# An expert stage of 71 tiles in place of 72

## The chip, the core and the metric

One core of a Trainium2 chip runs the whole program. The metric is the device time of one execution in microseconds (us), the median of several runs. TensorE multiplies matrices, DVE (VectorE) and ScalarE (ACT) do the element-wise work, GpSimd (POOL) issues the indirect transfers, SyncE (SP) the plain loads.

## What is computed

A "macaron" layer on x of 16 x 256 tokens with 256 features, float32:

```
x = x + 0.5 * moe(layernorm(x))
x = x + attention(layernorm(x))        # 16 heads of 128, causal, over 256 positions
x = x + 0.5 * moe(layernorm(x))        # the same weights as the first

moe(h): logits = h @ router_w.T        # 8 experts
        the two best experts of each token, their softmax weights scaled to sum 1
        out = sum over the two of weight * (silu(gate) * up) @ down.T,
              gate, up = split(h @ gate_up.T)   # 176 wide each
```

With two experts to a token, 4096 tokens make 8192 rows, spread over eight experts by the data.

## The kernel before, in words

Matrix products that need float32 accuracy are split into a high and a low part and done as three matmuls (`three`, lines 475 to 479). The 4096 tokens are 8 groups (G) of 512. Attention runs over these groups, head by head, and keeps TensorE busy.

Each of the two expert stages (`ffn_tiles(f)`, f = 0 before the attention, f = 1 after it) works on tiles of 128 rows, each belonging to one expert. Routing scatters each token's normalised row to its expert's region, a list of tiles (row and weight address of each) is computed on the chip, and the stage then runs MT tiles in order, unrolled in the program, with all indices i known and the addresses read from the list. Tiles beyond the last needed one point at a spare region of zeros. MT is 72 here: the number of tiles that 8192 rows can need, rounded up to a multiple of UNROLL = 4, since both the buffers (i % 4, or i % 2) and the list reads go by fours.

A tile passes through the engines in a pipeline. For tile i:

- SP loads its rows (`load_rows`, f = 0 line 410, f = 1 line 415), TensorE transposes them (`turn`, L527), ScalarE copies the high part (`rows_hi`), DVE makes the low part (`rows_lo`, L1209).
- TensorE multiplies by gate and up (`gate_up`), ScalarE takes a tanh (`tanh`, L810), DVE finishes the product (`hidden`, L1215 and L1217).
- TensorE transposes the hidden rows (`turn_hidden`, L557), ScalarE copies the high part (`hidden_hi`), DVE makes the low part (`hidden_lo`, L1221).
- TensorE multiplies by down (`down`), ScalarE copies the result out (`result`). All of ScalarE's copies have line 759.

The order on each engine is written out by hand. In iteration i TensorE does `turn(i+1)`, `gate_up(i)`, `turn_hidden(i-1)`, `down(i-2)`, ScalarE `rows_hi(i+1)`, `tanh(i)`, `hidden_hi(i-1)`, `result(i-2)`, DVE `rows_lo(i+1)`, `hidden(i)`, `hidden_lo(i-1)`. Behind the loop stand the rest of the last two tiles. Side jobs hang on fixed values of i.

In the first stage ScalarE stores results in pairs of tiles to y_rows (`store`, L831), the store of tiles i-4 and i-3 in an even iteration i; the result of an even tile waits until the store from its buffer pair has landed (L823). GpSimd later gathers the rows from there for each group. Behind the stage come the split of the first attention rows (`x_split`) and, on SP, the loads of seven blocks of attention weights, which wait for the last down product (L455).

In the second stage GpSimd scatters each result to its tokens in y_tokens (`tokens_out`, L1541). ScalarE loads a group's tokens back (`load_tokens(g)`, L839), once as many tiles are stored as the group can need: `enough(g)`, which for the last group is 71 tiles with MT = 72. Those loads sit at i = 45, 46, 54, ..., 70 (TOKENS_AT) and the stores of finished groups (`store_out`, L843) at i = 54, ..., 70 (OUT_AT); behind the loop ScalarE does `store_out(5)`, `load_tokens(7)`, `store_out(6)`, `store_out(7)`. DVE adds a group's tokens into the residual, one tile of additions (`add_tile`, L1271) per iteration from i = 49 (ADD_AT), and the rest behind the loop, the last group in `add_last`.

Of the kernel before, what the change touches and what calls it, by code (L numbers as in the profile page):

```python
# [31 lines left out]
I32 = mybir.dt.int32  # L32

P = 128
# [17 lines left out]
REGION = B * S + P  # L52
SPARE = E * REGION
UNROLL = 4
MT = -(-((TOPK * B * S + E * (P - 1)) // P) // UNROLL) * UNROLL
FIRST = (24, 32)
LEVELS = G + 1
TO_TILE = 1.5 * 2 ** 23 * P
# [105 lines left out]
def macaron(nc, x, ffn_w, qk_w, vo_w, router_w, ident_c, rank_c, mask_c, iota_c, out):  # L164
    with ExitStack() as ctx:
        def sb(name, shape, dt):
            return ctx.enter_context(nc.sbuf_tensor(name, shape, dt))
# [52 lines left out]
        taken = sb("taken", [P, E], F32)  # L220
        spans_first = sb("spans_first", [P, 3 * (E * spans(0) + 1)], F32)
        list_i = sb("list_i", [P, 2, 2], I32)
        tab_row = sb("tab_row", [P, MT], I32)
        tab_w = sb("tab_w", [P, MT], I32)
        tab_end = sb("tab_end", [P, E], I32)
        trash = sb("trash", [P, 8], F32)
        target = sb("target", [P, 8], U32)
# [137 lines left out]
        def _(sp):  # L365
# [17 lines left out]
            def tile_list(f, ph):  # L383

                sp.wait_ge(list_step, list_at(f, ph) + list_steps(f, ph))
                i0, n = ph * FIRST[f], (FIRST[f], MT - FIRST[f])[ph]
                for c, tab in enumerate((tab_row, tab_w)):
                    sp.dma_start(tab[0:1, i0:i0 + n], list_i[0:n, ph, c:c + 1]).then_inc(s_list, 16)

# [82 lines left out]
        def _(pe):  # L472
# [78 lines left out]
            def turn_hidden(f, i, u):  # L551
                n = f * MT + i
                pe.wait_ge(h_done, n + 1)
                if not early(n, 1):
                    pe.wait_ge(hlo_done, n)
                for c in range(2):
                    last = nc.tensor.transpose(ht_ps[0:HC, c * P:(c + 1) * P], hid[u][:, c * HC:(c + 1) * HC], ident[:])  # L557
                last.then_inc(ht_done, 1)

            def down(f, i, u, at):  # L560
                n = f * MT + i
                pe.wait_ge(hlo_done, n + 1)
                if not early(n, 2):
                    pe.wait_ge(y_done, n - 1)
                for c in range(2):
                    w = [wall[j][0:HC, bass.ds(at + KT * UP_COLS + c * D, D)] for j in range(2)]
                    a = [th[u % 2][j][:, c * P:(c + 1) * P] for j in range(2)]
                    last = three(dn_ps[u % 2][:, 0:D], a[0], a[1], w[0], w[1], c == 0, c == 1)
                last.then_inc(down_done, 1)
# [16 lines left out]
            def ffn_tiles(f):  # L586
                pe.wait_ge(split_lo, E + f * (VO_CHUNKS + E))
                pe.wait_ge(s_list, 32 * (2 * f + 1))
                at = weights_of(f, 0)
                turn(f, 0, 0)  # L590
                for i in range(MT):
                    u = i % UNROLL
                    if i + 1 < MT:
                        turn(f, i + 1, (u + 1) % UNROLL)
                    gate_up(f, i, u, at[i])
                    if u == 1 and i + 3 < MT:
                        at += weights_of(f, i + 3)
                    if i >= 1:
                        turn_hidden(f, i - 1, (u - 1) % UNROLL)
                    if f == 1 and i == 3:  # L600
                        pe.wait_ge(wo_added, 2 * NH * G)
                    if i >= 2:
                        down(f, i - 2, (u - 2) % UNROLL, at[i - 2])
                    if f == 0 and i == 61:
                        ln_transpose(la_pair(0), first_at[0:2], (logits_done, RB * RP))
                    if f == 0 and i == 63:
                        ln_transpose(la_pair(0) + 1, first_at[2:4])
                    if f == 1:
                        last_route(i)
                turn_hidden(f, MT - 1, UNROLL - 1)  # L610
                down(f, MT - 2, UNROLL - 2, at[MT - 2])
                down(f, MT - 1, UNROLL - 1, at[MT - 1])


            def project(done, ps, w, h, freed, H):
# [142 lines left out]
        def _(act):  # L758
# [14 lines left out]
            def split_vo_first():  # L773
                act.wait_ge(s_raw_vo[0], 16)
                copy(wall[0][:, VO_AT:VO_AT + VO_CHUNK], raw_first).then_inc(split_hi, 1)

            def xnt_copy(q, half, *used):

                act.wait_ge(xnt_ps_done, q + 1)
                for u in used:  # L780
                    act.wait_ge(*u)
                copy(xnt[:, :, half * 256:(half + 1) * 256], ln_ps[:].rearrange("p (k t) -> p k t", k=KT)).then_inc(xnt_done, 1)
# [29 lines left out]
            def hidden_hi(f, i, u):  # L812
                n = f * MT + i
                act.wait_ge(ht_done, n + 1)
                if not early(n, 2):
                    act.wait_ge(down_done, n - 1)
                copy(th[u % 2][0], ht_ps[0:HC, 0:D]).then_inc(hhi_done, 1)

            def result(f, i, u):
                n = f * MT + i  # L820
                act.wait_ge(down_done, n + 1)
                if f == 0 and i >= UNROLL and u % 2 == 0:
                    act.wait_ge(s_y[u // 2], 16 * (i // UNROLL))  # L823
                if f == 1 and i >= UNROLL:
                    act.wait_ge(s_tokens[u], 16 * (i // UNROLL))
                copy(y_sb[u], dn_ps[u % 2][:, 0:D]).then_inc(y_done, 1)

            def store(f, i, u):

                act.wait_ge(y_done, f * MT + i + 2)  # L830
                act.dma_start(y_rows[i * P:(i + 2) * P, :].rearrange("(t p) d -> p t d", p=P), y_pair[u // 2]).then_inc(s_y[u // 2], 16)  # L831
# [24 lines left out]
            def ffn_tiles(f):  # L856
                rows_hi(f, 0, 0)
                for i in range(MT):
                    u = i % UNROLL
                    if i + 1 < MT:  # L860
                        rows_hi(f, i + 1, (u + 1) % UNROLL)
                    if f == 0 and u % 2 == 0 and i >= UNROLL:
                        store(f, i - 4, (u - 4) % UNROLL)
                    tanh(f, i, u)
                    if i >= 1:
                        hidden_hi(f, i - 1, (u - 1) % UNROLL)
                    if i >= 2:
                        result(f, i - 2, (u - 2) % UNROLL)
                    if f == 1:
                        last_route(i)  # L870
                        if i in TOKENS_AT:
                            load_tokens(TOKENS_AT.index(i))
                        if i in OUT_AT:
                            store_out(OUT_AT.index(i))
                    if f == 0 and i in (61, 63):
                        xnt_copy(la_pair(0) + (i - 61) // 2, (i - 61) // 2, (logits_done, RB * RP))
                hidden_hi(f, MT - 1, UNROLL - 1)
                if f == 0:
                    store(f, MT - 4, 0)
                result(f, MT - 2, UNROLL - 2)  # L880
                result(f, MT - 1, UNROLL - 1)
                if f == 0:
                    store(f, MT - 2, 2)
                else:
                    for g in range(len(OUT_AT), G):
                        store_out(g)
                        if len(TOKENS_AT) <= g + 2 < G:
                            load_tokens(g + 2)
# [84 lines left out]
        def _(dve):  # L973
# [266 lines left out]
            def ffn_tiles(f):  # L1240
                rows_lo(f, 0, 0)
                for i in range(MT):
                    u = i % UNROLL
                    if i + 1 < MT:
                        rows_lo(f, i + 1, (u + 1) % UNROLL)
                    hidden(f, i, u)
                    if i >= 1:
                        hidden_lo(f, i - 1, (u - 1) % UNROLL)
                    if f == 0 and i in (1, 3, 5):
                        (list_need, list_prefix, list_out)[i // 2](0, 1)  # L1250
                    if f == 0 and i == 8:
                        rows_find(0, 0)
                    if f == 0 and i == 9:
                        rows_out(0, 0)
                    if f == 0 and i in FIRST_ADDS:
                        add_tile(0, FIRST_ADDS.index(i), True)
                    if f == 0 and i == 53:
                        ln_stats(la_pair(0), TILES, 0, (add_step, 2 * TILES))
                    if f == 0 and i == 57:
                        ln_norm(la_pair(0), la_call(0), 2, 0, first_at)  # L1260
                    if f == 1:
                        target_of(i, u)
                        last_route(i)
                    if f == 1 and i >= ADD_AT:
                        add_tile((i - ADD_AT) // TILES, (i - ADD_AT) % TILES)
                hidden_lo(f, MT - 1, UNROLL - 1)


            def add_rows(g, t, c, got):
# [392 lines left out]
```

## Time and profile before

| | |
|---|---|
| median of 3 runs | 1645.05 us (1644.09, 1645.05, 1647.97) |
| the profiled execution | 1646.89 us |
| its span, first to last instruction | 1644.7 us |
| mean granted TensorE clock | 0.988 |
| first expert stage, first product to last result | from about 87 to 250 us |
| attention | from about 252 to 1450 us |
| second expert stage | from about 1454 us to the end |

Times in rows are microseconds from the start of the span. A timeline row gives start, length, engine (with q: issued by that engine's queue), line, operation, what is written and read, shape, and in brackets the idle time before it and what ended it. A row of the chain gives start, length and what the end of the kernel was waiting for. A row of the windows gives each engine's busy time and instruction count in a stretch, the granted clock, the busy share of the DMA engines and GB/s.

### The profile page before, as it was taken

The page shows a single profiled execution, that of the slowest core. Times are in us where ns is not written, and L with a number is a line of the kernel's source. Part 1 is how long each engine was busy: PE and PEld are TensorE (multiplying, and loading weights), DVE is VectorE, ACT ScalarE, POOL GpSimd, SP SyncE. Part 2 cuts the span into 40 slices and gives each one's busy share as a digit, 9 for nine tenths or more (in the row PEclk, how much of TensorE's full clock was granted, in tenths as well). Part 3 has the DMA queues.
Part 4 walks back from the last instruction along what each step waited for, and adds up shares of the span by engine and source line. Part 5 has one row for each costly group of instructions (what it writes and reads, how often), then busy time and mean ns, then how long its engine had stood idle before and what let it go on. Part 6 is the DMA issues. An engine that isn't in the chain of part 4 may idle for free.

```text
span 1644.7 us, 32634 instructions
## 1 busy us (share of the span) xinstructions
PE 1551.2 (94%) x10304; PEld 1421.3 (86%) x10304; DVE 1028.5 (63%) x3547; ACT 776.2 (47%) x2213; POOL 572.6 (35%) x852
## 2 busy tenths in 40 slices
PE   5489998999999999999999999999999999979995
PEld 5479997988999899899989998998999898878995
DVE  6766764565565556565655656565565556667787
ACT  1345554545444444544444444444444445445553
POOL 2766101322333333433333243323333221325442
PEclk9999999999999999999999999999999999989998
DMA  6294532000000000000000000000000011125477
GB/s 248 99 305 142 152 116 106 24 1 2 14 14 14 14 20 8 27 11 17 11 17 16 12 20 11 24 4 23 14 14 14 29 35 43 54 75 156 129 238 230
DMA packets 70878, 102.95 MB, mean 63 GB/s; under 512 B 9148, under 2 KB 58172, under 8 KB 70716
## 3 DMA queue, kind: packets, MB, share of 16 engines
q1 hardware_dynamic: 35580, 44.16, 8.9%
q0 software_dynamic: 12672, 34.69, 6.1%
q10 hardware_dynamic: 22464, 22.02, 4.1%
q8 instruction: 91, 1.49, 0.4%
q14 instruction: 71, 0.58, 0.1%
HBM read 58.56 MB, written 42.28 MB: 61 GB/s over the span
## 4 chain that ended last, share of the span: by engine, by line
PE 80%; DVE 7%; issue 6%; POOL 3%; ACT 2%; DMA 2%; SPq 0%; DVEq 0%; POOLq 0%; ACTq 0%
PE bank L477 17%; PE bank L478 17%; PE bank L479 17%; PE bank L642 6%; PE bank L660 6%; PE bank L649 5%; PE bank L641 3%; PE bank L661 3%; POOL y_tokens L1541 2%; PE bank L500 1%; PE bank L527 1%; PE bank L490 1%; PE bank L557 1%; ACT area L895 1%; DVE wall_lo L986 1%
## 5 line engine op out<-in xcount | busy, mean ns | idle before, releaser
L1549 POOL TENSOR_TENSOR area<-area,rsum 128x128 f32<-128x128 f32 (+1 forms) x512 | 248.0, 504 | 796.2 <-DVE rsum L1336 793.2
L759 ACT ACTIVATE area<-bank 128x512 f32<-128x512 f32 (+1 forms) x528 | 283.3, 538 | 418.0 <-PE bank L479 232.8
L477 PE MATMUL bank<-wall_hi,xhi 128*128 128x256 f32 (+2 forms) x1088 | 355.8, 327 | 9.5 <-DVE xlo L1209 8.2
L895 ACT ACTIVATE area<-area,nmax 128x128 f32<-128x128 f32 (+1 forms) x512 | 228.3, 447 | 258.8 <-DVE nmax L1330 258.5
L1342 DVE COPY area<-bank 128x384 f32<-128x384 f32 x256 | 142.5, 557 | 307.9 <-PE bank L649 307.2
L478 PE MATMUL bank<-wall_lo,xhi 128*128 128x256 f32 (+2 forms) x1088 | 321.3, 295 | 0.0
L479 PE MATMUL bank<-wall_hi,xlo 128*128 128x256 f32 (+2 forms) x1088 | 318.3, 293 | 0.0
L1330 DVE CUSTOM_DVE_ANT_0 area<-bank,causal 128x128 f32<-128x128 f32 (+1 forms) x512 | 162.7, 355 | 104.3 <-PE bank L642 99.2
L477 PEld LDWEIGHTS bank<-wall_hi,xhi 128*128 128x128 f32 (+1 forms) x1088 | 206.0, 189 | 19.9 <-issue 17.7
L477 PE MATMUL bank<-xhi,wall_hi 128*128 128x512 f32 x512 | 213.6, 417 | 2.5 <-DVE xlo L1313 2.5
L478 PEld LDWEIGHTS bank<-wall_lo,xhi 128*128 128x128 f32 (+1 forms) x1088 | 208.3, 191 | 0.2
L479 PEld LDWEIGHTS bank<-wall_hi,xlo 128*128 128x128 f32 (+1 forms) x1088 | 206.9, 190 | 0.0
L479 PE MATMUL bank<-xhi,wall_lo 128*128 128x512 f32 x512 | 203.1, 397 | 0.0
L478 PE MATMUL bank<-xlo,wall_hi 128*128 128x512 f32 x512 | 201.6, 394 | 0.0
L477 PE MATMUL bank<-wall_hi 128*128 128x256 f32 x512 | 191.4, 374 | 8.5 <-DVE wall_lo L1367 7.6
L1347 DVE TENSOR_TENSOR resid<-bank,resid 128x512 f32<-128x512 f32 x256 | 175.6, 686 | 4.0 <-PE bank L479 3.8
L660 PE MATMUL bank<-area 128*128 128x256 f32 x512 | 153.7, 381 | 6.6 <-DVE area L1342 6.4
L642 PE MATMUL bank<-area 128*128 128x256 f32 x512 | 153.4, 381 | 0.0
L479 PE MATMUL bank<-wall_hi,wall_lo 128*128 128x256 f32 x512 | 144.1, 281 | 0.0
L478 PE MATMUL bank<-wall_lo,wall_hi 128*128 128x256 f32 x512 | 144.0, 281 | 0.0
L649 PE MATMUL bank<-ident,area 128*128 128x128 f32 x768 | 126.4, 274 | 2.9 <-POOL area L1549 2.9
L759 ACT ACTIVATE xhi<-bank 128x256 fp32r<-128x256 f32 (+1 forms) x288 | 109.5, 381 | 35.8 <-PE bank L527 27.1
(162 smaller groups left out, 2839.0 us busy)
## 6 DMA issues: line engine op xcount, KB each, us to landing
lo_plain<-ffn_w_dram SPq DMA_DIRECT2D x16, 608.0 KB, 7.7
lo_plain<-x_carry SPq DMA_DIRECT2D x72, 129.0 KB
area<-x_slots SPq DMA_DIRECT2D x72, 128.0 KB, 2.2
y_rows<-area ACTq DMA_DIRECT2D x36, 256.0 KB
resid<-x_dram SPq DMA_DIRECT2D x8, 512.0 KB, 7.5
lo_plain<-qk_w_dram SPq DMA_DIRECT2D x8, 512.0 KB, 6.1
hi_plain<-y_tokens ACTq DMA_DIRECT2D x8, 512.0 KB, 5.4
lo_plain<-y_tokens ACTq DMA_DIRECT2D x8, 512.0 KB, 4.5
```

The costliest lines, as they stand in the source:

```text
L477: mm(out_, a_hi, b_hi, start=start, stop=False, **kw)
L478: mm(out_, a_hi, b_lo, start=False, stop=False, **kw)
L479: return mm(out_, a_lo, b_hi, start=False, stop=stop, **kw)
L642: mm(s_ps[:, P:3 * P], q_sb[:, o + P:o + S], k_sb[:, o:o + S], start=True, stop=True).then_inc(s_done, 1)
L649: last = nc.tensor.transpose(pt_ps[:, i * P:(i + 1) * P], prob[b][:, i * P:(i + 1) * P], ident[:])
L660: mm(z_ps[:, b * S:(b + 1) * S], v[:, cs:cs + DH], pt_sb[:, 0:S], start=True, stop=False)
L759: copy = lambda o, i: nc.scalar.activation(o, i, ACT.Copy)
L895: nc.scalar.activation(prob[b][:, cs], prob[b][:, cs], ACT.Exp, bias=nmax[:, b, i:i + 1], scale=-1.0, accum_out=psum_e[:, b, i:i + 1]).the ...
L1330: v.tensor_tensor_reduce(out=prob[b][:, cs], in0=s_ps[:, cs], in1=causal[:, ms], scale=-1.0 / DH ** 0.5, scalar=3e38, op0=ALU.add, op1=ALU ...
L1342: v.tensor_copy(pt_sb, pt_ps[:, 0:3 * P]).then_inc(pt_out, 1)
L1347: v.tensor_tensor(r, wo_ps[:], r, ALU.add).then_inc(wo_added, 1)
L1549: p.tensor_tensor(prob[b][:, cs], prob[b][:, cs], rsum[:, b, i:i + 1].to_broadcast([P, w]), ALU.mult).then_inc(norm_done, 1)
```

## The change

MT becomes 64 + 7 = 71, the most tiles that 8192 rows of eight experts can need. The list in SBUF keeps 72 entries (LISTED), so that it is still read by fours. Both stages run 71 tiles. The buffers of the last two tiles follow their numbers in place of being 2 and 3. In the first stage, ScalarE's stores at the end are regrouped: tiles 68 and 69 as a pair behind the result of 69, and the last tile alone (`store_last`). All that is written in terms of MT follows, among it the additions left over for behind the loop in the second stage.

```diff
-MT = -(-((TOPK * B * S + E * (P - 1)) // P) // UNROLL) * UNROLL
+MT = TOPK * B * S // P + E - 1
+LISTED = -(-MT // UNROLL) * UNROLL
...
-        tab_row = sb("tab_row", [P, MT], I32)
-        tab_w = sb("tab_w", [P, MT], I32)
+        tab_row = sb("tab_row", [P, LISTED], I32)
+        tab_w = sb("tab_w", [P, LISTED], I32)
...
-                i0, n = ph * FIRST[f], (FIRST[f], MT - FIRST[f])[ph]
+                i0, n = ph * FIRST[f], (FIRST[f], LISTED - FIRST[f])[ph]
...
-                turn_hidden(f, MT - 1, UNROLL - 1)
-                down(f, MT - 2, UNROLL - 2, at[MT - 2])
-                down(f, MT - 1, UNROLL - 1, at[MT - 1])
+                turn_hidden(f, MT - 1, (MT - 1) % UNROLL)
+                down(f, MT - 2, (MT - 2) % UNROLL, at[MT - 2])
+                down(f, MT - 1, (MT - 1) % UNROLL, at[MT - 1])
...
+            def store_last():
+
+                act.wait_ge(y_done, MT)
+                act.dma_start(y_rows[(MT - 1) * P:MT * P, :], y_sb[(MT - 1) % UNROLL]).then_inc(s_y[(MT - 1) % UNROLL // 2], 16)
...
-                hidden_hi(f, MT - 1, UNROLL - 1)
+                hidden_hi(f, MT - 1, (MT - 1) % UNROLL)
+                result(f, MT - 2, (MT - 2) % UNROLL)
                 if f == 0:
-                    store(f, MT - 4, 0)
-                result(f, MT - 2, UNROLL - 2)
-                result(f, MT - 1, UNROLL - 1)
+                    store(f, MT - 3, (MT - 3) % UNROLL)
+                result(f, MT - 1, (MT - 1) % UNROLL)
                 if f == 0:
-                    store(f, MT - 2, 2)
+                    store_last()
...
-                hidden_lo(f, MT - 1, UNROLL - 1)
+                hidden_lo(f, MT - 1, (MT - 1) % UNROLL)
```

## Rows read from the trace of the kernel before

**Rows 1.** The page: busy time of the engines, and shares of the closing chain.

```profile
PE 1551.2 (94%) x10304; PEld 1421.3 (86%) x10304; DVE 1028.5 (63%) x3547; ACT 776.2 (47%) x2213; POOL 572.6 (35%) x852
...
PE 80%; DVE 7%; issue 6%; POOL 3%; ACT 2%; DMA 2%; SPq 0%; DVEq 0%; POOLq 0%; ACTq 0%
```

**Rows 2.** Timeline of ScalarE at the end of the first expert stage.

```profile
241.61 0.32 ACT L810 ACTIVATE area<-bank 128x176 f32<-128x176 f32 x1 [0.53 <-PE bank L479]
...
242.96 0.37 ACTq L831 DMA_DIRECT2D y_rows<-area  x1
243.73 0.32 ACT L810 ACTIVATE area<-bank 128x176 f32<-128x176 f32 x1 [0.53 <-PE bank L479]
...
248.44 0.38 ACT L759 ACTIVATE area<-bank 128x256 f32<-128x256 f32 x1 [0.45 <-PE bank L479]
```

**Rows 3.** The closing chain from the last result of the first stage.

```profile
249.58 0.39 ACT area L759
249.99 0.42 ACTq L831
...
250.51 0.64 ACT xhi L759
```

**Rows 4.** ScalarE's stores of line 831: count, duration (ns) and time to landing.

```profile
L831 ACTq DMA_DIRECT2D y_rows<-area x36: 366/391/417, 96.6 to 250.0; - x36
...
DMA to landing us min/median/max: 2.7/2.8/4.3
```

**Rows 5.** Timeline of ScalarE at the end of the second stage.

```profile
1620.92 0.32 ACT L810 ACTIVATE area<-bank 128x176 f32<-128x176 f32 x1 [0.84 <-PE bank L479]
...
1623.34 0.32 ACT L810 ACTIVATE area<-bank 128x176 f32<-128x176 f32 x1 [0.83 <-PE bank L479]
...
1624.43 0.93 ACTq L839 DMA_DIRECT2D hi_plain<-y_tokens  x2
1625.40 0.52 ACTq L843 DMA_DIRECT2D out_dram<-resid  x1
1626.02 0.32 ACT L810 ACTIVATE area<-bank 128x176 f32<-128x176 f32 x1 [1.36 <-PE bank L557]
...
1627.98 0.38 ACT L759 ACTIVATE xhi<-bank 88x256 fp32r<-88x256 f32 x1 [0.90 <-PE bank L557]
1628.78 0.38 ACT L759 ACTIVATE area<-bank 128x256 f32<-128x256 f32 x1 [0.42 <-PE bank L479]
1630.26 0.39 ACT L759 ACTIVATE area<-bank 128x256 f32<-128x256 f32 x1 [1.09 <-PE bank L479]
```

**Rows 6.** Timelines of TensorE and DVE in the same stretch.

```profile
1625.57 0.38 PE L557 MATMUL bank<-ident,area 128*88 128x128 f32 x2
...
1625.35 1.10 DVE L1271 SCALAR_TENSOR_TENSOR resid<-lo_plain,weight,resid 128x256 f32<-128x256 f32 x2
...
1630.32 1.12 DVE L1271 SCALAR_TENSOR_TENSOR resid<-hi_plain,weight,resid 128x256 f32<-128x256 f32 x2 [0.41 <-DMA hi_plain<-y_tokens]
```

**Rows 7.** The closing chain from the scatter of tile 70.

```profile
1629.44 3.15 DMA y_tokens<-area,target
...
1632.73 4.92 DMA lo_plain<-y_tokens
...
1637.82 1.69 DVE resid L1271 x4
```

**Rows 8.** Windows of 10 us: busy time of each engine, granted clock, DMA.

```profile
250.00:260.00 10.00, 7.99 (x31) 6.71 (x32) 2.75 (x6) 3.89 (x6) 0.00 (x0) 0.66 0.96 355
...
1430.00:1440.00 10.00, 7.50 (x40) 6.29 (x38) 5.55 (x23) 3.54 (x11) 3.11 (x6) 0.83 0.40 138
...
1450.00:1460.00 10.00, 5.33 (x20) 4.59 (x20) 5.32 (x10) 1.47 (x4) 0.00 (x0) 0.50 0.00 0
```

**Rows 9.** The same view, the last 2 us of TensorE's work.

```profile
1628.00:1630.00 2.00, 1.72 (x12) 1.45 (x11) 1.69 (x4) 0.75 (x2) 1.01 (x2) 0.90 1.05 348
```

## The prediction

> **What bounds the kernel now.** I read the page's shares first, then the chain of work that ended last, then the engines' timelines at the two places where an expert stage ends, because only those can change. TensorE is busy for 94% of the span and holds 80% of the chain; DVE, next, holds 7% [rows 1]. So a tile of TensorE work that is taken out of the middle of a steady stretch comes off the end of the kernel nearly whole, while one taken out of a stretch that another engine ends does not. The two expert stages differ in just this. In the first, the tanh of one tile follows that of the tile before by 243.73 - 241.61 = 2.12 us, each of them released by TensorE [rows 2]. Near the end of the second the step is 1623.34 - 1620.92 = 2.42 us, and the kernel then ends in a chain of transfers: the scatter of a tile's rows to tokens (3.15 us), the load of the last group's tokens (4.92 us), DVE's additions [rows 7], the store of the output. The end there hangs on one tile's result, not on how long TensorE is busy.
>
> **The first stage: one tile less.** Tile 71 goes, and with it on each engine one copy of the same sequence; tiles 0 to 69 keep every instruction and every side job (all of these have fixed tile numbers of at most 63, except the load of the first attention weights, which moves from tile 69 to 68 and is wanted only after the stage). Tile 70 becomes the last and does what 71 did, one step earlier: 2.12 us [rows 2]. What ended the stage moves with it: the last result (249.58), the issue of its store on ScalarE (249.99, 0.42 us), and the split of the first attention rows (250.51) [rows 3]. The seven weight loads wait for the last down product and so move with it too.
>
> Three details could take something of it.
> (a) The store of tiles 68 and 69 now stands behind the result of 69, in place of ahead of the result of 70. In the old frame that result runs from 248.44 to 248.82 [rows 2]; the store's issue, 0.37 to 0.42 us [rows 4], fits before the next result at 249.58 with some 0.3 us to spare, as that one waits for TensorE. Cost 0, or 0.42 us if the cover were gone.
> (b) The last store writes one tile (128 KB) in place of two. The issue of two took 0.366 to 0.417 us [rows 4]; a single tile I take as the same. The first to wait for its landing is GpSimd's first work of the attention, behind TensorE's first projections, scores and their softmax.
> (c) A wait that was early becomes the last one: the result of an even tile waits until the store from the same buffer has landed. For the result of 70 that store is issued at 242.96 [rows 2], and stays there, since it waits for results 66 and 67 only. It landed in 2.7 to 4.3 us elsewhere, 2.8 at the median [rows 4], so at 245.8 and at worst at 247.3. The result now wants to run at 249.58 - 2.12 = 247.46. It is covered at the worst by 0.2 us. Cost 0; at a landing of 5 us it would be 0.3 us, and all that is behind it late by as much.
> So the first stage gives 2.12 us, with 1.4 and 2.2 as its ends (all three details against it; a little off the last issue). The attention behind it is TensorE work, released by the end of the stage alone, and starts that much earlier.
>
> **The second stage: no step, only the end of the pipe.** The load of the last group's tokens waits for 71 tiles (the code's `enough(7)` is 64 + 7), so the 72nd was never on the closing chain: that chain begins with the scatter of tile 70, at 1629.44 [rows 7]. What tile 71 cost was its place ahead of tile 70's last parts: gate and up of 71 ran before the transpose and the down product of 70. I go through tile 70 anew, in the old frame (up to its own gate and up nothing changes).
> Transposing its hidden rows took TensorE from 1625.57 to 1625.95 behind tile 71's products [rows 6]; without them it is no later. Its copy on ScalarE is late for another reason: in the iteration of tile 70 ScalarE issues the load of group 6's tokens and the store of group 4's output, from 1624.43 to 1625.92, and its next instruction ran at 1626.02 [rows 5]. In the kernel before that was the tanh of tile 71, and the cost fell on a tile that did not count. Now it is the copy of tile 70 that starts there. DVE is free by then: it has one pair of instructions less and ends its additions of this tile no later than 1626.45 [rows 6]. From the copy on I take what the last tile took before: from its copy at 1627.98 to its result at 1630.26 is 2.28 us [rows 5], which gives 1626.02 + 2.28 = 1628.30. Tile 70's result was at 1628.78, so 0.48 us are gained. With a full clock the down product is shorter: the granted clock averages 0.90 over 1628 to 1630 us, 0.4 us at half speed, which is worth up to 0.2 us [rows 9]. I take 0.6 us.
>
> Behind it nothing else may be late. One more addition falls behind the loop (22 as well as 23): two tiles at 1.10 us [rows 6] after DVE's low part of tile 70, so near 1629.0, and the last load, which also waits for them through ScalarE's order, wants them only when tile 70's scatter has landed, near 1632. Group 6's additions wait for a load issued at the same place as before and begin at 1630.32 [rows 6]; four tiles take about 4.2 us and end near 1634.5, before the last tokens land near 1637. So DVE hides them; if it did not, 1.10 us would be the price of the extra tile. The scatter of tile 71 leaves the queues, and the store of group 5 goes out some 1.2 us earlier: both can move the 3.15 and the 4.92 us, and I allow 0.5 us to either side for it. So the second stage gives 0.6 us, with 0 and 1.2 as ends.
>
> **The sum.** 2.12 + 0.6 = 2.7 us, with ends of 1.4 and 3.4. The profiled execution took 1646.89 us, 2.19 us over its span, and comes to 1644.2. It lies 1.84 us over the median of the three runs (1645.05, from 1644.09 to 1647.97); off the median the sum gives 1642.3 us. That is 0.16%, and a measurement of this kernel can tell about 0.3% (4.9 us) from no change.
>
> **The clock at the seams.** At the end of the first stage TensorE idles and its clock falls to 1.2 GHz. Of 250 to 260 us the mean is 0.66, so it ran for 6.8 us at half; TensorE was busy for some 5 of them, which cost 2.5 us [rows 8]. The entry into the second stage has the same, with 0.50 over ten whole microseconds. The shortest such stretch of the run lies in 1430 to 1440, where a mean of 0.83 makes 3.4 us. If work begins 2.1 us earlier and the fall or the rise do not move with it, the loss changes by a part of such a stretch. The Trainium skill, "TensorE: Matmul & The Clock Gate", part 1 (The HAM clock gate), says that the window by which activity is judged is free-running and doesn't start afresh with the kernel, and that the penalty therefore varies from run to run. By that rule no shift at the seams would belong to the change: it would be scatter in both kernels, as the 3.9 us between three runs of the kernel before suggest without proving it.
>
> **Rivals.**
> 1. The end of the second stage gives a full step of 2.42 us. The pace of rows 5 speaks for it; against it the closing chain starts at tile 70, which keeps its start, and ScalarE's issues in that iteration. 2.12 + 2.42 = 4.5: 1640.5 us.
> 2. The end gives nothing: the scatter of tile 70 comes earlier into the load of group 6 (issued at 1624.43, in use at 1630.32) and lands when it did. The transfers overlap already, which speaks for it; against it, the bytes of tile 71 are gone. 2.1 us: 1642.9 us.
> 3. The fall of the clock at the head of the attention goes away: 2.5 us more, 1639.8 us. TensorE's gap there stays as long as it was, which speaks against it.
> 4. Slower than before: the clock comes back later at both seams, by a stretch of 3.4 us each. Work at half clock loses half of that: 1.7 us twice, 3.4 in all, and 1642.3 + 3.4 = 1645.7 us, 0.7 over the median. It decides from 5.4 us more of half clock in busy time. For it: the clock at both seams hangs on where the gaps fall. Against it: the gaps keep their length, and nothing says that both get worse.
> That 71 tiles do not do the same work is no rival: 8192 rows in eight blocks of 128-row tiles need at most 64 + 7.
>
> **Chances and range.** The forecast 0.60; rival 1 0.10; rival 2 0.12; rival 3 0.08; rival 4 0.10. The range runs from 1639.3, past rivals 1 and 3, to 1645.6, near rival 4 and with the scatter of a median of a few runs. Faster by over 0.3% (under 1640.1) needs rival 3, or rival 1 with a little luck: 0.09. Slower by over 0.3% (over 1650) needs more than rival 4: 0.03. The rest, 0.88, is within 0.3%.
>
> **What the profile after would show.** Right: the last tile's result of the first stage near 247.5, the attention's instructions all some 2.1 us earlier with the same gaps, the copy of tile 70's hidden rows in the second stage right behind the two issues of ScalarE, its result about 2.3 us later, and a closing chain of the same lengths from scatter to last store. Wrong: ScalarE waiting for a store's landing ahead of the first stage's last result; a step of 2.4 at the end; other lengths of the low clock at the seams than those of rows 8; or, for the whole view, attention heads that do not start earlier.

## The result, and the profile after

The changed kernel takes 1643.46 us (median of 16 runs, 1640.88 to 1647.32), the kernel before in the same comparison 1645.7 us (16 runs, 1642.5 to 1647.97). The medians differ by 2.2 us; the ratio as estimated from all these runs is 0.9984, 95% interval 0.9977 to 0.9991, that is 2.6 us less, between 1.5 and 3.8. A repeat gave 0.9984 too (0.9975 to 0.9993). Forecast were 1642.3 us and 0.16%. The forecast of the whole was right; of its two terms one was not, and the two profiles show that already.

First the end of the first expert stage: ScalarE's timeline of the changed kernel, which answers to [rows 2, 3] (the tanh is now line 816, a pair's store 837, the last tile's store 781).

```profile
237.77 0.32 ACT L816 ACTIVATE area<-bank 128x176 f32<-128x176 f32 x1 [0.53 <-PE bank L480]
...
239.89 0.32 ACT L816 ACTIVATE area<-bank 128x176 f32<-128x176 f32 x1 [0.53 <-PE bank L480]
...
241.23 0.37 ACTq L837 DMA_DIRECT2D y_rows<-area  x1
241.78 0.32 ACT L816 ACTIVATE area<-bank 128x176 f32<-128x176 f32 x1 [0.58 <-PE bank L480]
...
244.97 0.37 ACTq L837 DMA_DIRECT2D y_rows<-area  x1
245.73 0.38 ACT L760 ACTIVATE area<-bank 128x256 f32<-128x256 f32 x1 [0.79 <-PE bank L480]
246.14 0.35 ACTq L781 DMA_DIRECT2D y_rows<-area  x1
246.59 1.15 ACT L760 ACTIVATE xhi<-xnt 128x512 fp32r<-128x512 f32 x2 [0.48 <-ACT area L760]
```

The tanh rows are those of tiles 68, 69 and 70. The store of tiles 68 and 69 (244.97) ends before the last result begins, and what ended ScalarE's 0.79 us without work ahead of that result (245.73) was TensorE, not the landing of the store issued at 241.23. From the tanh of tile 68 to the first split copy it takes 8.82 us, against 11.02 before (tile 68's tanh, at 239.49, stands one step of 2.12 us ahead of the first of rows 2; the copy is at 250.51). A step and a little more is gone: 2.20 us.

Then the end of the second stage, ScalarE again, which answers to [rows 5].

```profile
1615.30 0.32 ACT L816 ACTIVATE area<-bank 128x176 f32<-128x176 f32 x1 [0.83 <-PE bank L480]
...
1617.73 0.32 ACT L816 ACTIVATE area<-bank 128x176 f32<-128x176 f32 x1 [1.07 <-PE bank L480]
...
1618.83 0.93 ACTq L845 DMA_DIRECT2D hi_plain<-y_tokens  x2
1619.80 0.52 ACTq L849 DMA_DIRECT2D out_dram<-resid  x1
1620.41 0.38 ACT L760 ACTIVATE xhi<-bank 88x256 fp32r<-88x256 f32 x1 [1.36 <-PE bank L558]
...
1622.40 0.38 ACT L760 ACTIVATE area<-bank 128x256 f32<-128x256 f32 x1 [1.21 <-PE bank L480]
1623.33 0.38 ACTq L849 DMA_DIRECT2D out_dram<-resid  x1
```

The copy of tile 70's hidden rows starts right behind the two transfers that ScalarE issues, as forecast, and the result of tile 70 comes 4.67 us behind its tanh, against 5.44 in rows 5 (1628.78 - 1623.34): 0.77 us earlier. But look at the closing chain of the changed kernel, against [rows 7].

```profile
1623.06 5.14 DMA y_tokens<-area,target
...
1628.34 4.24 DMA lo_plain<-y_tokens
...
1632.74 1.68 DVE resid L1277 x4
```

The scatter of tile 70 takes 5.14 us to land in place of 3.15, the load behind it 4.24 in place of 4.92. The two together take 1.3 us more. From the tanh of tile 70 to the end of the span it is 21.87 us; it was 21.34. The second stage has not become shorter at its end but longer.

The profiled executions differ by 5.1 us of span (1644.7 and 1639.6), about twice the difference of the medians. Cut at the three points used above (tile 68 of the first stage, the split copy, tile 70 of the second) that is: 1.72 us up to tile 68 of the first stage, 2.20 in the closing of the first stage, 1.69 in the stretch from the split copy to tile 70 of the second, and -0.53 behind. The first and the third hold no instruction that was changed. The windows of the changed kernel show part of the third, against [rows 8].

```profile
240.00:250.00 10.00, 6.77 (x40) 5.72 (x39) 4.95 (x10) 5.10 (x12) 0.00 (x0) 0.90 0.47 149
250.00:260.00 10.00, 9.93 (x56) 8.54 (x54) 3.34 (x13) 4.45 (x10) 0.98 (x2) 0.93 0.70 283
```

At the head of the attention the mean clock is 0.90 and 0.93 over 20 us, 3.4 us at half speed; before, it was 6.8 us [rows 8].

### The profile page after: what moved, and what is told of

The parts are those of the page before. It is cut to its first block, busy times and chain, and to the rows that moved or that the text cites. A ratio compares the mean times of both kernels' runs of the same rounds, so it can differ in the third digit from the quotient of the medians.

```text
span 1639.6 us, 32513 instructions
## 1 busy us (share of the span) xinstructions
PE 1544.1 (94%) x10272; PEld 1415.4 (86%) x10272; DVE 1026.1 (63%) x3538; ACT 773.8 (47%) x2205; POOL 572.8 (35%) x851
## 4 chain that ended last, share of the span: by engine, by line
PE 80%; DVE 7%; issue 5%; ACT 3%; POOL 3%; DMA 1%; DVEq 0%; SPq 0%; ACTq 0%; POOLq 0%
PE bank L478 17%; PE bank L479 17%; PE bank L480 17%; PE bank L643 6%; PE bank L661 6%; PE bank L650 5%; PE bank L642 3%; PE bank L662 3%; PE bank L501 1%; POOL y_tokens L1547 1%; PE bank L528 1%; PE bank L558 1%; PE bank L491 1%; ACT area L901 1%; DVE wall_lo L992 1%
## 5 line engine op out<-in xcount | busy, mean ns | idle before, releaser
L760 ACT ACTIVATE xhi<-bank 88x256 fp32r<-88x256 f32 (+1 forms) x284 | 108.1, 381 | 35.2 <-PE bank L528 24.8
```

What stands on the lines that cost most here:

```text
L760: copy = lambda o, i: nc.scalar.activation(o, i, ACT.Copy)
```

## The experiments

The question was what the second stage gives, and why its scatter lands later. The measure that decides is the profile's own: *closing 1*, from the tanh of tile 68 of the first stage to the split copy; *closing 2*, from the tanh of tile 68 of the second stage to the end of the span; *result*, from that tanh to the result of tile 70; *landing*, from the start of tile 70's scatter to the issue of the last load, which waits for it; *load*, from that issue to DVE's first addition. All in us, each worked out from the timelines of one profile; ratios are to the kernel before.

| kernel | tiles | closing 1 | result | landing | load | closing 2 | ratio (95% interval) |
|---|---|---|---|---|---|---|---|
| before | 72, 72 | 11.02 | 10.30 | 3.29 | 5.09 | 26.20 | |
| stage0 | 71, 72 | 8.81 | 10.31 | 3.24 | 4.77 | 25.84 | 0.9976 (0.9967 to 0.9985) |
| stage0_again | 71, 72 | 8.82 | 10.30 | 3.24 | 4.86 | 25.93 | 0.9974 (0.9964 to 0.9985) |
| after | 71, 71 | 8.82 | 9.52 | 5.28 | 4.40 | 26.72 | 0.9984 (0.9977 to 0.9991) |
| after, repeat | 71, 71 | 8.82 | 9.50 | 5.34 | 4.21 | 26.58 | 0.9984 (0.9975 to 0.9993) |
| stage1 | 72, 71 | 11.04 | 9.52 | 5.41 | 4.26 | 26.70 | 1.0006 (0.9997 to 1.0014) |
| late_out | 71, 71 | 8.82 | 9.53 | 4.00 | 4.24 | 25.30 | 0.9982 (0.9973 to 0.9991) |
| before_late | 72, 72 | 11.03 | 10.30 | 3.25 | 4.00 | 25.07 | 0.9998 (0.9988 to 1.0008) |
| out4_end | 71, 71 | 8.82 | 9.21 | 3.91 | 4.12 | 24.76 | 0.9971 (0.9956 to 0.9985) |
| load69 | 71, 71 | 8.84 | 9.12 | 3.73 | 4.14 | 24.61 | 0.9968 (0.9958 to 0.9979) |
| at69 | 71, 71 | 8.83 | 9.75 | 3.34 | 4.23 | 24.84 | 0.9961 (0.9947 to 0.9974) |
| both | 71, 71 | 8.82 | 9.17 | 2.65 | 4.20 | 23.63 | 0.9956 (0.9943 to 0.9970) |
| both_again | 71, 71 | 8.82 | 9.81 | 2.55 | 4.20 | 24.08 | 0.9961 (0.9948 to 0.9974) |
| before_both | 72, 72 | 11.03 | 10.36 | 2.56 | 4.11 | 24.55 | 0.9993 (0.9983 to 1.0003) |

**The change again, and its halves.** The repeat changes nothing. For the halves MT became a pair, one count for each stage, (71, 72) in stage0 and (72, 71) in stage1, and each use of it takes its stage's count:

```diff
-MT = TOPK * B * S // P + E - 1
+MTS = (71, 72)
```

> The changed kernel once more, for a second profile. From the tanh of tile 68 to the first split copy of the attention (closing of the first stage): 8.8 us, against 11.0 in the kernel before, by every theory. From the tanh of tile 70 in the second stage to the end of the span it was 21.9 us in the first profile, against 21.4 before. Theory 'collision' (the scatter of tile 70 now runs beside the store of group 5's output, which is issued 0.3 us behind it in place of 0.8, and lands in 5.1 us in place of 3.2): the landing is again over 4.5 us and the stretch at least 21.4 us. Theory 'scatter of runs' (the 5.1 us was chance): the landing is near 3.2 us and the stretch near 20.6 us. Time 0 to 4 us under the kernel before.

> Only the first expert stage runs 71 tiles, the second 72. Closing of the first stage 8.8 us, of the second as before: landing of tile 70's scatter near 3.2 us, 21.4 us from the tanh of tile 70 to the end. All theories: 2.1 us off the kernel before, which is the whole gain of the change if the collision takes away what the second stage gives, and three quarters of it if not.

> Only the second expert stage runs 71 tiles, the first 72. Closing of the first stage 11.0 us as before. Theory 'collision': the result of tile 70 comes 0.5 to 0.8 us earlier, its scatter lands in over 4.5 us, and the closing takes 21.4 to 22 us: no gain, or half a microsecond lost. Theory 'scatter of runs': 20.6 to 20.8 us, 0.6 us gained. In the timing both lie within 0.1% of the kernel before; the profile decides.

> 71 tiles in the first stage alone, once more: the timing gave 0.24% off the kernel before, with an interval from 0.15 to 0.33%, where its profile's stretches make 2.2 us (0.13%). If the excess is scatter (the start of the program and the low clock at the seams), the closing of the first stage is again 8.8 us and the ratio nearer to 0.9987. If the first stage really gives 4 us, the ratio is again under 0.998.

The chain of the repeat, and behind it that of the kernel with 71 tiles in the first stage alone:

```profile
1623.35 5.21 DMA y_tokens<-area,target
...
1628.69 4.04 DMA lo_plain<-y_tokens
```

```profile
1626.09 3.10 DMA y_tokens<-area,target
...
1629.33 4.60 DMA lo_plain<-y_tokens
```

The late landing is no chance: with the transfers in their old order, all three profiles with 71 tiles in the second stage have it (5.28 to 5.41 us) and all three with 72 do not (3.24 to 3.29). So the second stage alone gives nothing (ratio 1.0006) and the first stage gives the whole, as the theory of a collision said. The first stage's timing, 0.24 and 0.26%, is 4.0 and 4.3 us, more than the 2.2 of its closing, and the second run did not bring it nearer to 0.9987. That excess is taken up below.

**One store out of the way.** The last load of tokens goes ahead of the store of group 5's output, in the changed kernel (late_out) and in the kernel before (before_late):

```diff
-                    for g in range(len(OUT_AT), G):
-                        store_out(g)
-                        if len(TOKENS_AT) <= g + 2 < G:
-                            load_tokens(g + 2)
+                    load_tokens(G - 1)
+                    for g in range(len(OUT_AT), G):
+                        store_out(g)
```

> The changed kernel with the last load of tokens issued ahead of the store of group 5's output in place of behind it, so that this store no longer runs beside the scatter of tile 70. Theory 'collision': the scatter lands in 3.5 us or less, 1.5 us or more sooner, and the closing of the second stage falls from 21.9 to near 20.3 us if the last load does not suffer; if the store then slows the load by its own 512 KB (1.3 us at the 390 GB/s seen there), only 0.3 us are left. Theory 'scatter of runs': landing and closing as in the repeat of the changed kernel within 0.5 us.

> The kernel before (72 tiles in both stages) with the last load of tokens issued ahead of the store of group 5's output. There the store came 0.8 us behind the scatter of tile 70, which landed in 3.15 us. From the tanh of tile 70 to the end it took 21.3 us (21.0 in the kernel with 71 tiles in the first stage alone). Theory 'the gap decides' (a store 0.8 us behind leaves the scatter alone, one 0.3 us behind does not): landing 3.0 to 3.2 us and closing 21.0 to 21.4 us, so that against 20.4 us for the changed kernel with the same order the tile is worth 0.6 to 0.9 us, as forecast. Theory 'the order is worth the same in both': the closing falls by 1.4 us here too, to 19.9 us, and the tile is worth nothing even without the collision.

The chain of late_out, then that of before_late:

```profile
1625.22 3.86 DMA y_tokens<-area,target
...
1629.22 4.08 DMA lo_plain<-y_tokens
```

```profile
1626.73 3.11 DMA y_tokens<-area,target
...
1629.98 3.84 DMA lo_plain<-y_tokens
```

In the changed kernel the scatter lands 1.3 us sooner and the load does not suffer (closing 2 falls by 1.3 to 1.4 us). In the kernel before the landing stays, as the theory of the gap said, yet the closing falls by 0.8 to 1.1 us, since there the load gains. So with this store away the two kernels stand at 25.30 and 25.07, and tile 72 is still worth nothing: the store of group 5 is part of the cause and not all of it.

**The transfers ahead of the scatter.** At tile 70 ScalarE issues the load of group 6 (1 MB) and the store of group 4 (0.5 MB). In at69 both are issued at tile 69, in load69 the load alone; in out4_end the store of group 4 goes behind the last load; both is at69 with the order of late_out; before_both is the same in the kernel before. The edit of at69, of which load69 has the first line alone; in out4_end OUT_AT ends with 66, and behind the loop stand store_out(5), load_tokens(7), store_out(4), (6) and (7):

```diff
-TOKENS_AT = (45, 46, 54, 58, 62, 66, 70)
-OUT_AT = (54, 58, 62, 66, 70)
+TOKENS_AT = (45, 46, 54, 58, 62, 66, 69)
+OUT_AT = (54, 58, 62, 66, 69)
```

> The changed kernel with the load of group 6's tokens and the store of group 4's output issued by ScalarE in the iteration of tile 69 in place of 70, so that they don't stand ahead of the copy of tile 70's hidden rows. Theory 'ScalarE's issues hold up tile 70' (as the prediction has it): the result of tile 70 comes 4.2 us behind its tanh, in place of 4.7; the issues now cost 0.3 to 0.5 us in the step from tile 69 to 70, and from the tanh of tile 68 to the end it takes 26.3 to 26.7 us, against 26.7. The traffic of the load and of the store is then 2 us older when the scatter goes out: by the theory 'collision' in its wider form (any traffic beside the scatter slows it, not the store of group 5 alone) the landing falls under 5 us and the stretch to some 25.5 us.

> The changed kernel with only the load of group 6's tokens (1 MB) issued at tile 69; the store of group 4's output (0.5 MB) stays at tile 70 and that of group 5 ahead of the last load. Theory 'all traffic ahead of and beside the scatter counts by its bytes': the load is over 2.4 us earlier, so the landing of tile 70's scatter falls from 5.2 us to between 3.2 (all moved) and 4 us, and the stretch from the tanh of tile 68 to the end from 26.7 to 25.0 to 25.5 us. If the store of group 4 alone were the cause: landing still 5 us.

> The changed kernel with only the store of group 4's output (0.5 MB) moved, from tile 70 to behind the last load of tokens. By bytes it should do what moving the store of group 5 (0.5 MB too) did: landing 3.8 to 4.0 us in place of 5.2, closing from the tanh of tile 70 near 20.4 us in place of 21.8. If only the store issued beside the scatter mattered: landing 5 us, closing 21.5 us or more. The copy of tile 70's hidden rows comes some 0.5 us earlier, as ScalarE issues one transfer less ahead of it.

> Both moves: the last load ahead of the store of group 5, and ScalarE's other two transfers a tile earlier. With the store alone moved it took 25.3 us from the tanh of tile 68 to the end, and the scatter landed in 3.9 us. Theory 'collision' in its wider form: landing 3.2 us or less, 24.6 us. Narrow form: landing 3.9 us, 25.0 to 25.3 us. Time 2 to 5 us under the kernel before.

> The changed kernel with both moves once more: the timing gave 0.44% off the kernel before from few runs, where the profile's stretches make 2.2 us of the first stage and 2.5 to 3 us of the closing, 0.3%. Expected: ratio 0.9960 to 0.9975, landing near 2.5 us and 23.6 us from the tanh of tile 68 to the end again.

> The kernel before (72 tiles in both stages) with both moves: the last load of tokens ahead of the store of group 5, and the load of group 6 and the store of group 4 issued at tile 69. Against the changed kernel with both moves, which took 23.6 us from the tanh of tile 68 to the end. Theory 'the 72nd tile's place is worth 0.6 to 0.8 us, and traffic took it away': 24.2 to 24.5 us here. Theory 'it is worth nothing in any order': 23.5 to 23.8 us. Time, by the first, 2.8 us over the changed kernel with both moves (2.2 of the first stage and 0.6), by the second 2.2.

In at69 the store of group 5 goes out 0.25 us ahead of the scatter (ScalarE's timeline), and still the scatter lands in 3.21 us (the chain):

```profile
1624.12 0.38 ACTq L849 DMA_DIRECT2D out_dram<-resid  x1
```

```profile
1624.37 3.21 DMA y_tokens<-area,target
```

The narrow theory, by which the store's distance behind the scatter decides, falls with that. By these runs what counts is how much other traffic the DMA engines still have: taking away 0.5 MB of either store gives 3.77 to 3.86 us, the load a tile earlier 3.7 (by the table's measure), load and store a tile earlier 3.21, and with all three out of the way, in both:

```profile
1623.31 2.50 DMA y_tokens<-area,target
...
1625.96 4.03 DMA lo_plain<-y_tokens
```

The DMA queues show in what way. In the changed kernel GpSimd issues the scatters of tiles 68, 69 and 70 here (its timeline):

```profile
1619.33 1.08 POOL L1547 DMA_INDIRECT y_tokens<-area,target  x1 [1.42 <-ACT area L760]
1621.47 1.02 POOL L1547 DMA_INDIRECT y_tokens<-area,target  x1 [1.06 <-ACT area L760]
1623.06 1.08 POOL L1547 DMA_INDIRECT y_tokens<-area,target  x1 [0.57 <-ACT area L760]
```

What passed on the queues (packets, MB, share of 16 engines; q10 carries ScalarE's transfers, q0 the scatters; a queue without a row moved nothing), from 1619.4 to 1622.8 us and then from 1623 to 1628.3 us:

```profile
q10 hardware_dynamic: 708, 0.71, 72.9%
...
q10 hardware_dynamic: 1339, 1.32, 71.9%
q0 software_dynamic: 144, 0.39, 18.5%
```

The same in the kernel before, where these scatters are issued at 1624.93, 1627.36 and 1629.44, from 1625 to 1628.4 us and then from 1628.4 to 1632.7 us:

```profile
q10 hardware_dynamic: 739, 0.74, 71.4%
...
q10 hardware_dynamic: 1191, 1.19, 81.7%
q0 software_dynamic: 144, 0.39, 23.3%
```

In both kernels no scatter moves a byte for 3.4 us behind the issue of tile 68's, while 0.71 and 0.74 MB of the load of group 6 and the store of group 4 pass; then three scatters go (0.39 MB is three times 128 KB). In the changed kernel two of the three tiles' bytes had passed by 1626.4 us, so the 5.14 us of tile 70's landing are in the main a wait behind other transfers, those of its own queue among them. Counted from the issue of group 6's load to that of the last load, which waits for the scatter, it is 8.23 to 8.30 us in five profiles: before, stage0 and its repeat, before_late, and also late_out, though there the scatter goes out 4.2 us behind the load of group 6 and in the others 5.0. In the three profiles with 71 tiles in the second stage and the old order it is 9.51 to 9.63 us; in these the store of group 5 goes out 4.5 us behind that load, in the three with 72 tiles and the old order 5.7 to 5.9 us. Of the 2.1 us by which the landing grew, some 0.75 (4.00 in late_out against 3.25 in before_late) are thus the earlier scatter's wait for the same transfers, and 1.3 the store of group 5. Why the packets of the one queue wait while those of the other pass, no run here shows.

The Trainium skill, "DMA: Bandwidth & Descriptors", section "Issuing engines are not separate DMA queues", says that transfers issued by different engines run on the same 16 DMA engines and interleave. The trace agrees for the stretches of the landing, in which both queues move bytes; in the 3.4 us ahead only one does. Its section "Anatomy of one DMA" puts one transfer from GpSimd at about 2.0 us plus its bytes over 436 GB/s, which for 128 KB makes an estimate of 2.3 us; the trace comes near it in the two profiles of both (2.41 and 2.50 us), where 0.01 and 0.16 MB of ScalarE's transfers pass during the landing, and lies far above it in the changed kernel (5.14).

The worth of the 72nd tile shows when the traffic is away: closing 2 of both is 23.63 and 24.08 us, of before_both 24.55. That is 0.5 to 0.9 us, the 0.6 of the forecast, and theory and number hold there. The timing says 0.9956 and 0.9961 against 0.9993, which is 5 to 6 us where the closings of both stages make 2.7 to 3.1; the excess is taken up below.

## Why the prediction was right, and where it was not

**The first stage: held.** 2.20 us measured, 2.12 forecast; all 14 profiles have closing 1 at 11.02 to 11.04 with 72 tiles and at 8.81 to 8.84 with 71. The three details cost nothing: (a) the moved store ended at 245.34, the next result began at 245.73; (b) the store of a single tile was issued in 0.35 us in place of 0.42, which with the wait behind it is the extra 0.07 us; (c) the last result waited for TensorE.

**The second stage: the mechanism up to the result held, the term failed behind it.** The copy of tile 70 stood behind ScalarE's two issues, and the result came 0.77 us earlier where 0.48 to 0.7 had been worked out. That the issues do hold it up shows in both, load69 and out4_end, where the result comes 9.1 to 9.2 us behind the tanh of tile 68, against 9.5. (In at69 and both_again it comes at 9.75 and 9.81, since the clock fell to 1.2 GHz at the start of the last down product and not behind it. The window of at69 in which it fell, columns as in rows 8:)

```profile
1622.00:1623.00 1.00, 0.87 (x4) 0.88 (x5) 0.85 (x3) 0.33 (x1) 0.39 (x1) 0.63 1.06 381
```

What failed is the sentence that allowed 0.5 us to either side for the scatter and the load. By the table's means over the profiles in the old order, the landing grew from 3.3 to 5.3 us and the load shrank from 4.9 to 4.3, net 1.5 us against the change. The term "0.6 us, with 0 and 1.2 as ends" is -0.7 us (0.8 gained at the result, 1.5 lost behind it, and closing 2 shows it: 25.84 to 26.20 with 72 tiles, 26.58 to 26.72 with 71), outside its own ends. The prediction had named the mechanism as its second rival, with the price at zero gain and a chance of 0.12: the scatter comes earlier into transfers that stay where they are. Its counter-argument, that the bytes of tile 71 are gone, weighed 128 KB against the 2 MB of load and stores that were on the way. That a scatter issued earlier lands no earlier is what late_out and before_late show (8.23 and 8.27 us behind the load of group 6); the store of group 5 then made it worse than this rival had it. The rows to ask were there: in the kernel before, the load of group 6 had been issued 5.0 us ahead of the scatter (1624.43 and 1629.44), and DVE got its data at 1630.32, behind the scatter's issue; and in the same trace the scatters' queue stood still for 3.4 us behind the issue of that load.

**The sum.** By the profiles' closings the change gives 2.2 - 0.7 = 1.5 us. The timings say 2.6 us, with an interval whose low end is this 1.5. Nine of the ten profiled kernels with 71 tiles in the first stage are timed 0.8 to 2.9 us better than their closings say: stage0 and its repeat take 4.0 and 4.3 us less than the kernel before, where the closings make 2.6 and 2.5. The tenth, late_out, is not (0.1 us worse), and the three others with 72 tiles there are timed 0.5 to 0.8 us worse. The profiles place the excess where nothing was changed. Up to tile 68 of the first stage the four profiles with 72 tiles there need 238.30 to 239.85 us (mean 239.13), the ten with 71 need 237.61 to 239.00 (mean 238.17); 0.4 us of the difference of 1.0 is there by tile 2, and the rest arises between tiles 10 and 14. There ScalarE waits for the landing of a pair's store, 3.1 us in the kernel before and 1.6 in the changed one, and the step from tile 12 to 14 takes 4.38 to 6.24 us with 72 tiles and 4.44 to 5.54 with 71. From the split copy to tile 68 of the second stage it is 1365.86 to 1368.48 (mean 1367.46) against 1366.10 to 1367.69 (mean 1366.84). The ranges overlap, and one profile to a kernel does not settle whether this is chance. With 71 tiles in the first stage the tensor y_rows is a tile smaller too, and whether that matters was not tried. The excess stays open; without it, the forecast would have been some 1 us too good. That the sum of 2.7 us came within 0.1 us of the timed 2.6 is therefore in part luck: a term that was 1.3 us too high and an excess that nobody forecast nearly cancel.

**The clock at the seams: chance, as the rule had it.** At the head of the attention the clock fell, in the 14 profiles, between 0.7 us before and 1.5 us after the split copy. In ten of them it fell no later than 0.5 us behind the copy and stayed low for 6.8 us; in four it fell 1.2 to 1.5 us behind it and stayed low for 3.4. Both occur with 72 tiles in the first stage (6.8 in before, stage1 and before_both, 3.4 in before_late) and with 71 (6.8 seven times, 3.4 in after, its repeat and load69). Neither rival 3 nor rival 4 is seen as an effect of the change. The rule of the free-running window, which the prediction took from the Trainium skill, "TensorE: Matmul & The Clock Gate", part 1 (The HAM clock gate), agrees with this.

**Rival 1** (a full step of 2.42 us at the end) is out: with the three transfers away the tile is worth 0.5 to 0.9 us.

## What to carry to other kernels

A tile taken out of a pipelined loop is worth a whole step only where the stage hands on to work that starts from its last tile; where the end already hangs on an earlier tile, it is worth only that tile's shorter wait, and here less than nothing. A transfer at the end of the critical chain must be priced with the other bytes that are on the way when it is issued: count them from the issues in the timeline, and see in the DMA queues whether its own queue moves at all, as moving the chain earlier by 0.8 us against transfers that stay put cost 2.0 us of landing. Once the last tile has moved, look over the side transfers whose places were chosen for the old end; putting three of them out of the way (two constants and an order) makes it 0.39 to 0.44% off the kernel before, where the change alone has 0.16%.

## What was not expected

One and the same 128 KB scatter landed in 2.4 to 5.2 us, by the transfers beside it. The load that followed shows the reverse: 4.60 to 4.92 us where a store was issued 2.4 to 2.6 us ahead of it (before, stage0 and its repeat), 4.04 to 4.24 where it was 5.0 to 5.1 us ahead (after, its repeat and stage1), 3.84 to 4.08 with none ahead (before_late, before_both, both and its repeat, late_out).

That the kernel before kept its landing of 3.1 us with and without the store of group 5, while the changed kernel fell from 5.2 to 3.9 us, goes with where that store stands behind the load of group 6 (5.8 and 4.5 us); by what rule the engines took the packets of the two queues was not tried.
